# The first output stage's beginning: the low parts of the query weights in quarters, the second tile's loads between those weights, and three of its quarters projected early

**Profile.** The page is one execution under the profiler, slowest core; times in us unless marked ns, Lnnn a source line. Parts: engine busy times, 40 slices in busy tenths (PEclk is TensorE's granted clock), DMA queues, the critical chain, the costliest instruction groups (busy, mean ns, idle before and its releaser), DMA issues. The chain is left out here.

```text
span 2319.1 us, 36892 instructions
## 1 busy us (share of the span) xinstructions
PE 2104.6 (91%) x10838; PEld 1693.7 (73%) x10839; DVE 1382.4 (60%) x3032; ACT 942.7 (41%) x2030; POOL 878.1 (38%) x979
## 2 busy tenths in 40 slices
PE   5799999995799999689999999999999799949994
PEld 5688888884677777578888888888887578824442
DVE  5455555555888888467767777677777545631110
ACT  3233332334332323355566665666656422212331
POOL 4200000000766666545343443434434256523552
PEclk9999999997899999799999999999999899969997
DMA  6312221117344454432223222222221185425555
GB/s 202 104 40 65 74 68 52 53 57 231 95 152 143 141 154 144 134 123 71 63 63 79 70 69 76 62 70 62 65 67 37 53 246 161 142 82 111 91 91 108
DMA packets 290938, 230.23 MB, mean 99 GB/s; under 512 B 150194, under 2 KB 257314, under 8 KB 288482
## 3 DMA queue, kind: packets, MB, share of 16 engines
q1 hardware_dynamic: 279234, 197.01, 28.9%
q0 software_dynamic: 8736, 18.39, 4.7%
q10 hardware_dynamic: 2880, 13.75, 1.7%
HBM read 140.30 MB, written 92.46 MB: 100 GB/s over the span
## 5 line engine op out<-in xcount | busy, mean ns | idle before, releaser
L2394 ACT ACTIVATE ca_prob<-ca_ps_s,ca_down,ca_scales 112x487 f32<-112x487 f32 x256 | 194.0, 758 | 241.3 <-DVE ca_down L2522 241.2
L2203 POOL TENSOR_TENSOR ca_k<-ca_k 125x512 f32<-125x512 f32 x64 | 83.0, 1297 | 325.9 <-DVE ca_k L2485 325.9
L2518 DVE TENSOR_REDUCE ca_top<-ca_ps_s 112x1 f32<-112x487 f32 x256 | 168.1, 657 | 41.9 <-PE ca_ps_s L77 41.2
L630 POOL COPY sa_val<-lat_v 112x128 f32<-112x128 f32 (+1 forms) x64 | 19.4, 305 | 427.2 <-PE sa_ps_o L689 426.9
L76 PE MATMUL out_ps_y<-out_w_lo,out_o_hi 128*128 128x512 f32 x448 | 178.4, 398 | 0.0
L75 PE MATMUL ca_ps_p<-ca_w_hi,ca_c_hi 128*125 128x512 f32 x384 | 157.2, 409 | 14.6 <-DVE ca_w_lo L2539 10.0
L75 PE MATMUL out_ps_y<-out_w_hi,out_o_hi 128*128 128x512 f32 x308 | 128.5, 417 | 38.3 <-DVE out_o_lo L1276 14.7
L2512 DVE TENSOR_TENSOR ca_pT_lo<-ca_ps_t,ca_pT_hi 125x448 fp32r<-125x448 f32 x256 | 152.4, 615 | 2.4 <-ACT ca_pT_hi L2402 2.4
L77 PE MATMUL ca_ps_p<-ca_w_hi,ca_c_lo 128*125 128x512 f32 x384 | 152.8, 398 | 0.0
L76 PE MATMUL ca_ps_p<-ca_w_lo,ca_c_hi 128*125 128x512 f32 x384 | 152.6, 397 | 0.0
L2293 PEld LDWEIGHTS ca_ps_t<-ca_ident,ca_prob 112*125 112x125 f32 x1024 | 131.8, 188 | 19.1 <-ACT ca_prob L2394 11.3
(11 more groups left out here) (300 smaller groups left out, 6121.5 us busy)
## 6 DMA issues: line engine op xcount, KB each, us to landing
self_outT<-sa_ov SPq DMA_DIRECT2D x64, 224.0 KB, 2.4
out_o_raw<-self_outT SPq DMA_DIRECT2D x56, 256.0 KB, 2.9
cross_qT<-out_qt SPq DMA_DIRECT2D x56, 256.0 KB, 2.4
ca_q_raw<-cross_qT SPq DMA_DIRECT2D x64, 224.0 KB, 2.8
cross_outT<-ca_ov SPq DMA_DIRECT2D x64, 224.0 KB, 3.0
out_o_raw<-cross_outT SPq DMA_DIRECT2D x56, 256.0 KB, 3.8
expert_raw<-in_expert_w SPq DMA_DIRECT2D x8, 1536.0 KB
ca_c_first<-in_ctxT SPq DMA_DIRECT2D x15, 750.0 KB, 5.1
```

The lines of the kernel that those rows point to most:

```text
L2203: pool.tensor_tensor(k1[0:m, :], k1[0:m, :], k2[0:m, :], ALU.add).then_inc(k_added.sem, 1)
L2394: act.activation(prob[j % 2][:, 0:KV], ps_s[j % 2][:, 0:KV], ACT.Exp, bias=down[:, j:j + 1], scale=scales[par][:, n:n + 1], accum_out=tota ...
L2518: dve.tensor_reduce(top[:, j:j + 1], ps_s[j % 2][:, 0:KV], AX.X, ALU.max, negate=True).then_inc(topped.sem, 1)
```

**Starting point.**

- median of three runs: 2322.53 us
- the profiled execution's own time: 2320.86 us
- its span in the trace: 2319.1 us
- PE busy over the span: 2104.6 us (91%)
- DVE, ACT, POOL busy over the span: 1382.4, 942.7, 878.1 us
- 570 to 590 us: PE, DVE, POOL busy: 15.62, 15.34, 11.82 of 20 us
- 590 to 610 us: PE, DVE, POOL busy: 7.42, 17.73, 13.21 of 20 us
- 610 to 630 us: PE, DVE, POOL busy: 20.00, 17.89, 13.99 of 20 us
- 690 to 940 us: PE busy, PEclk: 239.22 of 250 us, 0.99

**Reference program.**

```python
x = x + out.reshape(b, s, H * V_DIM) @ o_proj_w.T   # self-attention's output projection and residual
...
q = (layernorm(x) @ Wq.T).reshape(bsz, draft_len, H, HD)
q = rms_norm(q, q_norm_w)                             # per head of 128
q = q * cos(pos * inv_freq) + rotate_half(q) * sin(pos * inv_freq)
```

**Patch.** The low parts of the query weights, in quarters of 512 columns for each of the four parts, are spread anew: GpSimd takes parts 0, 2 and 3, VectorE part 1. TensorE waits for each quarter by itself. On the queue of transfers, the rotation tables' inputs go first, and the second tile's four quarters lie between the four parts of query weights. On TensorE the second tile's quarters 1 and 2 are projected before the first tile's queries, quarter 2 just behind the first tile's turn. The angles of position 0 are made before the first tile's residual is added, those of positions 1 and 2 behind the first tile's first and third rotation; the table of position 1 is made by GpSimd ahead of the third unit of the first tile.

```diff
+    def blank(self, dve):
+        dve.memset(self.pos_i[:, :, :], 0).then_inc(self.zeroed, 1)
...
             residual(0, 0)
+            guest.load(sp)
             ahead_of.load(sp, NQ)
+            load(1, 0)
             ahead_of.load(sp, NQ + 1)
-            guest.load(sp)
+            load(1, 1)
+            load(1, 2)
+            ahead_of.load(sp, NQ + 2)
+            load(1, 3)
             residual(1, 1)
-            for c in range(NQ):
-                load(1, c)
-            ahead_of.load(sp, NQ + 2)
             ahead_of.load(sp, NQ + 3)
...
+            def low_q(c):                                   # GpSimd
+                pool.wait_ge(wq_hi_ready, c + 1)
+                for k in range(KD):
+                    pool.tensor_tensor(wq_lo[:, c, k, :], wq_raw[:, c, k, :], wq_hi[:, c, k, :], ALU.subtract)\
+                        .then_inc(wq_lo_ready[c], 1)
+
+            low_q(0)
             layer.root(pool, 0, minus_half)
-            for c in range(2, NQ):
-                pool.wait_ge(wq_hi_ready, c + 1)
-                pool.tensor_tensor(wq_lo[:, c, :, :], wq_raw[:, c, :, :], wq_hi[:, c, :, :], ALU.subtract)\
-                    .then_inc(wq_lo_ready[c], 1)
             guest.make(pool, 0, 0, 0)
-            guest.make(pool, 1, 0, 1)
+            low_q(2)
...
                 unit(t, 0, h, par)
-                if last:
+                if first:
+                    low_q(3)
+                elif last:
...
                 if not last:
                     layer.root(pool, t + 1, minus_half)
+                if first:
+                    guest.make(pool, 1, 0, 1)
                 unit(t, 2, h, par)
...
                 if first:                                   # ScalarE, body of a tile
-                    split(2)
                     split(3)
-                    guest.sine(act, 0, 0)
-                    guest.sine(act, 1, 1)
...
                 square(t, 1)
-                if not first:
+                if first:
+                    guest.sine(act, 1, 1)
+                else:
                     keep(t - 1, 2)
...
                 keep(t, 1)
+                if first:
+                    guest.sine(act, 2, 0)
...
             split(1)
+            guest.sine(act, 0, 0)
+            split(2)
             body(0, 0, 0, first=True)
...
                 if first:                                   # VectorE, body of a tile
-                    low(1, 2)
+                    for k in range(1, KD):
+                        low_q(1, k)
                     low(1, 3)
-                    guest.angles(dve, 0, 0)
-                    guest.angles(dve, 1, 1)
...
                 rotate(t, 0, par)
-                if not last:
+                if first:
+                    guest.angles(dve, 1, 1)
+                elif not last:
                     guest.angles(dve, t + 2, par)
...
                 rotate(t, 2, par)
+                if first:
+                    guest.angles(dve, 2, 0)
+
+            guest.blank(dve)
...
+            low(1, 0)
             guest.prepare(dve)
+            guest.angles(dve, 0, 0)
+            low(1, 1)
             add(0, 0, 0)
-            for c in range(2):
-                if c:
-                    scale(0, 0)
-                dve.wait_ge(wq_hi_ready, c + 1)
-                dve.tensor_tensor(wq_lo[:, c, :, :], wq_raw[:, c, :, :], wq_hi[:, c, :, :], ALU.subtract)\
-                    .then_inc(wq_lo_ready[c], 1)
-                low(1, c)
+            low_q(1, 0)
+            scale(0, 0)
+            low(1, 2)
             body(0, 0, 0, first=True)
...
                 for k in range(KD):                         # TensorE, query
+                    if isinstance(t, int) and t == 0:
+                        pe.wait_ge(wq_lo_ready[i], k + 1)
...
-                if not last:                                # TensorE, body of a tile
+                if not first and not last:
                     project(t + 1, 1 - par, 1)
                 query(t, 1, par)
                 if not first:
                     turn_q(t - 1, 2)
-                if not last:
-                    project(t + 1, 1 - par, 2)
+                    if not last:
+                        project(t + 1, 1 - par, 2)
...
             project(1, 1, 0)
+            project(1, 1, 1)
             turn(0, 0)
+            project(1, 1, 2)
             body(0, 0, first=True)
```

More of the change, by code:

```diff
@@ L878, in store @@
         sp.dma_start(self.tables[b], self.tab[par][:, 0:4, :, :]).then_inc(self.put[par].sem, 16)
+    def blank(self, dve):
+        dve.memset(self.pos_i[:, :, :], 0).then_inc(self.zeroed, 1)
     def prepare(self, dve):
         HF = self.HF
-        dve.memset(self.pos_i[:, :, :], 0).then_inc(self.zeroed, 1)
         dve.wait_ge(self.loaded, 96)
@@ L1168, in body @@
                 unit(t, 0, h, par)
-                if last:
+                if first:
+                    low_q(3)
+                elif last:
                     guest.make(pool, t + 2, h + 1, par)
-                elif not first:
+                else:
                     guest.make(pool, t + 1, h + par, 1 - par)
@@ L1318, in _, with low_q @@
             HF = HD // 2
+            def low_q(c, k):
+                dve.wait_ge(wq_hi_ready, c + 1)
+                dve.tensor_tensor(wq_lo[:, c, k, :], wq_raw[:, c, k, :], wq_hi[:, c, k, :], ALU.subtract)\
+                    .then_inc(wq_lo_ready[c], 1)
             def body(t, h, par, ahead=True, first=False, last=False):
@@ L1397, in query @@
                     wait(pe, lo, t)
-                if isinstance(t, int) and t == 0:
-                    pe.wait_ge(wq_lo_ready[i], 1)
                 wait(pe, q_rot, t, i - 2)
                 for k in range(KD):
+                    if isinstance(t, int) and t == 0:
+                        pe.wait_ge(wq_lo_ready[i], k + 1)
                     mm = mm3(pe, ps_p[i % 2][:, :], xh[par][:, k, :], xl[par][:, k, :], wq_hi[:, i, k, :], wq_lo[:, i, k, :],
```

**Effect.** The edit hardly moved the run time (-0.15%).

The changed kernel took 2318.61 us (median of 19 runs, 2310.29 to 2321.99) beside 2321.22 us (2316.47 to 2325.24, 19 runs) of the kernel before. The ratio is 0.9985, with a 95% interval of 0.9978 to 0.9992: 3.5 us faster, between 1.9 and 5.1 (2.6 us by the two medians). Forecast were 2308.5 us and a gain of 14 us.

The account below looks back on a forecast made before the run. The prediction took TensorE, busy without a break from 610 us, to bound the stage. Old waits of 20.8 us plus 4 for slow matmuls minus 11 of new waits gave about 14 us gained, at 2308.5 us (range 2300.5 to 2317).

Parts of the forecast that it names:

- old waits of 20.84 us: TensorE's three idle times in the stage's first two tiles: 6.85, 1.41 and 12.58 us, counted as gain.
- the 4 us that the forecast had added for slow matmuls: Estimated cost of slow matmuls in the stage's beginning, some 4 us, beside a granted clock of 0.71; counted as gain.
- the long waits for the second tile's first low part (6.85 us) and for the first rotated query (12.58 us): TensorE's waits in the first two tiles; earlier angles, table and loading should make the 6.85 and 12.58 us almost go.
- The 1.41 us for the first tile's low part: TensorE's wait of 1.41 us for the first tile's first low part, counted in the 20.84 us.
- three new waits: New TensorE waits in the first two tiles: 3 to 4, 2 to 3 and up to 6 us; 11 subtracted.
- Before the second tile's second quarter: New TensorE wait of 3 to 4 us expected before the second tile's second quarter.
- before the first tile's last query: New TensorE wait of 2 to 3 us expected before the first tile's last query.
- before the second tile's first query: New TensorE wait of up to 6 us, since VectorE makes position 2's angles ahead of that tile's low part.
- the forecast's own way to no gain: VectorE, held by quartered subtractions, delivers the second tile's normed low part late; TensorE loses 20 us, time stays 2322 us.
- the stage's end moves by what the beginning gains: TensorE, busy without a break from 610 us, bounds the stage; its end moves by TensorE's loss in the first two tiles.
- 20.8 + 4 - 11: The forecast's sum: old waits 20.8 plus slow matmuls 4 minus new waits 11, about 14 us gained.

**Why the prediction was wrong.**

The main cause of the small gain: TensorE's old waits of 20.84 us went, but new ones of 14.05 us came in their place, nearly all because VectorE was late with what TensorE needs. Behind these new waits the matmuls ran as slowly as they had behind the old ones, so the 4 us that the forecast had added for slow matmuls did not come.

Two causes of the new waits were tried. One is order: angles and sine of position 2 stand in front of the second tile's high and low part, on VectorE and on ScalarE, where TensorE waits 4.32 us. With these alone moved behind the kernel took 2310.27 us, where the changed kernel took 2318.53 on the same chip. The other is hold: GpSimd's quartered subtractions stretch operations of VectorE, from 0.33 to 1.30 us. With the subtractions alone cut to 32 columns (the low parts left out) the kernel took 2313.62 us, with both edits 2307.14, which is 16.5 us (13.0 to 20.0) under the kernel before.

The steps of the forecast that failed, by size: the 4 us for the lower clock (measured: nothing), a wait of 3.29 us before the second tile's turn that it left out, and about 1.2 us lost behind the beginning, which it put at nothing.

Point by point:

- **That the long waits for the second tile's first low part (6.85 us) and for the first rotated query (12.58 us) would almost go: right.** The change loads that tile between the weights and makes the first table early; 0 and 0.24 us of these waits are left. The 1.41 us for the first tile's low part went as well.
- **That three new waits would take 11 us of the gain back: right, but they were not all.** Before the second tile's second quarter 3 to 4 us were forecast and 4.38 measured, before the first tile's last query 2 to 3 and 1.82, before the second tile's first query up to 6 and 4.32: 10.52 us for the three (12.13 in a second trace). Left out was a fourth, 3.29 us before the second tile's turn (1.16 in a second trace): the rotation of the first tile's second quarter, two low parts, the residual and the statistics follow on VectorE behind angles that took 6.9 us instead of 3.0 (585.12 to 592.0 us). The forecast saw the delay at the query and did not follow it on to the next thing in VectorE's order.
- **That the second tile's normed low part might come so late that TensorE loses 20 us there, the forecast's own way to no gain: right in place, not in size.** The wait there was the one of 4.32 us.
- **That 4 us of slow matmuls, which the forecast saw in a granted clock of 0.71 of full speed, would come back: wrong.** Without its waits the beginning took 57.4 us before and 57.6 after. The changed kernel's matmuls still ran slowly behind the new waits. Its timeline of TensorE ahead of the wait of 4.32 us and behind it:

```profile
604.27 0.39 PE L75 MATMUL out_ps_y<-out_w_hi,out_o_hi 128*128 128x512 f32 x1
604.50 0.39 PE L76 MATMUL out_ps_y<-out_w_lo,out_o_hi 128*128 128x512 f32 x1
...
609.45 0.50 PE L75 MATMUL out_ps_p<-out_wq_hi,out_xh 128*128 128x512 f32 x1 [4.32 <-DVE out_xl L1308]
...
610.27 0.63 PE L75 MATMUL out_ps_p<-out_wq_hi,out_xh 128*128 128x512 f32 x1
610.70 0.63 PE L76 MATMUL out_ps_p<-out_wq_lo,out_xh 128*128 128x512 f32 x1
```

  and the kernel before, behind its wait of 12.58 us:

```profile
608.34 0.63 PE L76 MATMUL out_ps_p<-out_wq_lo,out_xh 128*128 128x512 f32 x1
608.76 0.63 PE L77 MATMUL out_ps_p<-out_wq_hi,out_xl 128*128 128x512 f32 x1
```

  Matmuls start 0.23 us apart ahead of the wait of 4.32 us, 0.43 from 610.27 on, and 0.43 in the kernel before. Counting the matmuls of 512 columns that took 0.6 us or more instead of 0.39, the kernel before has 10 behind its wait of 6.85 us and 9 behind that of 12.58; the changed kernel has 7, 5 and 7 behind its waits of 4.38, 3.29 and 4.32. That is 19 in either, at 0.2 us each about 3.8 us. So the size was right and the step wrong: the same cost came again behind shorter waits. In the second trace of the changed kernel it grew, to 29 of them, which is its 2 us more. The granted clock did rise, from 0.71 to 0.91 between 590 and 610 us, but TensorE was busy in only 7.42 of these 20 us before. Without its waits the stretch took 56.7 us with the order alone mended (67.64 - 9.98 - 0.99), 57.1 with the narrow subtractions alone (67.47 - 9.88 - 0.50), and 55.0 with both edits (62.97 - 4.72 - 3.28), where 6 such matmuls were left behind the waits.
- **That the stage's end moves by what the beginning gains: nearly.** Of 6.7 us, 5.5 were left when the cross-attention's first product started: 399.17 us behind the stage's first matmul (950.80 - 551.63), before 404.69 (957.62 - 552.93). About 1.2 us were lost in the later tiles and at the stage's end, for example 1.11 and then 0.86 instead of 0.76 us of waiting in every second tile. All kernels that hold the change show these longer waits; why was not tried.

So the sum, 20.8 + 4 - 11, should have read 20.8 + 0 - 14.1 - 1.2, or 5.5 us, a little above the measured interval of 1.9 to 5.1 us; a second trace of the same kernel gave 3.3 us in the stage (404.69 - 401.36). The direction, to which the forecast gave a chance of 0.85, came out, with a quarter of the forecast size.

The stretched operations are what the Trainium skill's page "SBUF — State Buffer", section "SBUF: two separate sides", leads one to expect: VectorE and GpSimd share a port pair as an exclusive lock. A VectorE operation in a 2-port mode needs it, and so does one with two inputs in SBUF (the on-chip memory) beside a GpSimd operation that reads SBUF; whichever starts second blocks until the first has finished. The trace agrees: the angles' steps took 1.30 and 1.29 us beside GpSimd's subtractions and 0.33 each beside short ones, while a product with one input from TensorE's result took 0.69 us beside a series. That these steps of the angles, which have one input, run in such a mode is not shown by any row.

**What to carry to other kernels.**

When a long wait is taken away by moving work to an earlier place, follow the order of every engine that got the work, item by item, up to the next thing the bounding engine needs; work for a later tile belongs behind the parts of the next one. A granted clock that is low over a stretch is no sum to be won back: count the matmuls that really ran slowly and the wait each group stands behind, and take the cost off only where no wait comes in its place; here three waits of 3.3 to 4.4 us brought as many slow matmuls as two of 6.9 and 12.6. Cutting an operation of GpSimd into quarters did not end its hold on VectorE: low parts of VectorE took some 4.9 us each beside whole ones (9.70 us for two), 1.61 us beside quarters and 0.69 alone, and a chain of seven small ones, four of them held, took 6.9 us instead of 3.0.

**What the runs showed of the hardware that was not expected.**

- A wait of 4.32 us was followed by matmuls 0.43 us apart just as one of 12.58 us was; in the changed kernel's trace the wait of 1.82 us was not. With both edits a wait of 1.55 us was (6 of them) and one of 1.86 us was not, so the length of the wait alone does not tell.
- GpSimd's three series of quarters took 17.2 us (5.66 + 6.29 + 5.22) where 14.5 were forecast from 9.63 us for two whole parts; whether VectorE's operations between the quarters hold GpSimd up in turn, or four operations cost more than one, was not tried.
- Four subtractions of 32 columns still took 1.51 to 1.80 us, so about 0.4 us each for a sixteenth of the columns of a quarter that took 1.3 to 1.6.
